# Two PSUM copies on VectorE while the pipeline fills, and the magnitude in the slot of the sign

### Which function is being tuned?

```python
def conv_ref(x, gamma, beta_bn, W, b):        # x is already layer-normed over channels
    xn = (x - mean(x)) * rsqrt(var(x) + 1e-4) * gamma + beta_bn     # statistics over all images and pixels
    m = mean(abs(xn), axis=channel)                                  # the magnitude
    y = conv3x3(sign(xn), sign(W)) + b
    return relu(y * conv3x3(m, box / 9) * mean(abs(W)))              # box filter of the magnitude

x = x + conv_ref(ln_channels(x), ...)
t = tokens(x)                                  # one token per pixel, 64 channels
n = ln(t)
combine = top2_renormalized(softmax(n @ router_w.T))                 # 8 experts
t = t + n + sum_e combine[:, e] * (gelu(n @ w1[e] + b1[e]) @ w2[e] + b2[e])
```

### What was edited?

While filling, the copy of the parts and the copy of the sums out of PSUM are done by VectorE, at the end of its slot, in place of ScalarE. In every slot the magnitude (the absolute value of the normalized chunk, on ScalarE) is taken for the chunk whose sign the same slot takes: right behind the sign while filling, and between the centring and the copy of the parts in later slots. Before, it was taken one slot later, behind the first pair of GELUs. The constants and the waits of the other engines stay as they are.

```diff
@@ -905,18 +905,22 @@
                     on(tau, j, WEIGH, gap_tanh)
                     if e:
                         gelu(tau, j, 0)
-                    on(tau, j, MAG, magnitude)
                     on(tau, j, CONV, relu)
                     if e:
                         gelu(tau, j, 1)
                     on(tau, j, SIGN, sign)
+                    if filling(7 * tau.n + j):
+                        on(tau, j, SIGN, magnitude)
                     if e:
                         gelu(tau, j, 2)
                     on(tau, j, CENT, centred)
-                    copy_parts(tau, j)
+                    if not filling(7 * tau.n + j):
+                        on(tau, j, SIGN, magnitude)
+                        copy_parts(tau, j)
                     if e:
                         gelu(tau, j, 3)
-                    copy_sums(tau, j)
+                    if not filling(7 * tau.n + j):
+                        copy_sums(tau, j)
 
             steps(act, step)
 
@@ -1183,6 +1187,26 @@
                 nc.vector.tensor_tensor(ob[:, b, :], acc_b[:, :CH], x1t[:, e.r, at(k)], ALU.add).then_inc(out_done, 1)
 
 
+
+            def copy_sums(tau, j):
+                n, runs = slots(tau, j, MAG, LOGIT)
+                if not runs:
+                    return
+                dve.wait_ge(sums_ps, n + MAG + 1)
+                wait(dve, stat_ps, n + MAG)
+                nc.vector.tensor_copy(stat[:], sums_bank(n)[0:STAT, :CH]).then_inc(stat_done, 1)
+
+            def copy_parts(tau, j):
+                n, runs = slots(tau, j, BPART, COMB)
+                if not runs:
+                    return
+                dve.wait_ge(ct_ps, n + BPART + 1)
+
+                wait(dve, cb_ps, 8 * n)
+                if peeled(n):
+                    wait(dve, beta_ps, upto(n + CONV))
+                    wait(dve, rb_ps, upto(n + NORM))
+                nc.vector.tensor_copy(ct[:, (tau.r + j + COMB) % 2, :], parts_bank(n)[0:KP, 0:CH]).then_inc(ct_done, 1)
 
             def spread8(a):
                 return a.unsqueeze(2).broadcast_to([TP, NT * 2, NE])
```

### Where does the old version spend its time?

One profiled execution on the slowest core, in us unless ns is written; L12 is line 12 of the kernel. 1 busy time (PEld: TensorE's weight loads), 2 busy tenths in 40 slices (PEclk: granted clock), 3 DMA queues, 4 the chain that ended last, 5 costly groups with the idle time before them and its releaser, 6 DMA issues.

```text
span 1744.5 us, 44808 instructions
## 1 busy us (share of the span) xinstructions
PE 1661.5 (95%) x10257; PEld 638.7 (37%) x10257; DVE 1366.4 (78%) x4983; ACT 1138.8 (65%) x2111; POOL 685.1 (39%) x2180
## 2 busy tenths in 40 slices
PE   6999948799999999999999999999999999999998
PEld 2333313233333333333333333333333333333332
DVE  3888842788888888888878888888888888778786
ACT  4666636567676666676766676666676667656554
POOL 2444402634444443444434444444343444444320
PEclk8999958899999999999999999999999999999999
DMA  5888646322222222222222222222222221110000
GB/s 163 256 258 256 226 143 175 86 74 77 75 73 79 71 77 72 74 79 71 72 78 73 79 71 72 78 70 82 68 76 76 72 80 55 44 43 17 22 23 27
DMA packets 121785, 159.74 MB, mean 92 GB/s; under 512 B 20368, under 2 KB 121216, under 8 KB 121504
## 3 DMA queue, kind: packets, MB, share of 16 engines
q1 hardware_dynamic: 120480, 155.84, 29.5%
q10 hardware_dynamic: 1024, 0.85, 0.2%
HBM read 78.64 MB, written 51.38 MB: 75 GB/s over the span
## 4 chain that ended last, share of the span: by engine, by line
PE 78%; issue 8%; POOL 5%; DVE 4%; ACT 2%; SPq 1%; POOLq 1%; DMA 1%; DVEq 0%; ACTq 0%
PE bank L716 23%; PE bank L741 20%; PE bank L646 7%; PE bank L489 6%; PE bank L727 5%; PE bank L683 4%; PE bank L504 4%; PE bank L496 4%; PE bank L738 2%; POOL rtz L1338 1%; POOL rtz L1339 1%; POOL rtz L1337 1%; PE bank L702 1%; POOL prt L1340 1%; ACT hid L899 1%
## 5 line engine op out<-in xcount | busy, mean ns | idle before, releaser
L1175 DVE TENSOR_TENSOR hs<-bank,hid 128x448 f32<-128x448 f32 x896 | 553.3, 618 | 216.4 <-ACT hid L899 213.9
L899 ACT ACTIVATE hid<-bank,b1s 128x448 f32<-128x448 f32 x896 | 519.0, 630 | 275.8 <-PE bank L716 275.5
L716 PE MATMUL bank<-u,w1s 64*128 64x448 f32 x1792 | 459.0, 589 | 8.4 <-issue 5.6
L741 PE MATMUL bank<-hs,w2s 128*64 128x448 f32 x1792 | 426.6, 552 | 0.8 <-DVE hs L1175 0.8
L1337 POOL TENSOR_TENSOR rtz<-rt 112x8 f32<-112x8 f32 x336 | 67.0, 199 | 419.7 <-DVE rt L1156 402.2
L716 PEld LDWEIGHTS bank<-u,w1s 64*128 64x128 f32 x1792 | 135.2, 185 | 222.0 <-ACT hid L899 163.5
L1390 POOL TENSOR_TENSOR x1t<-x1t,u 128x448 f32<-128x448 f32 x112 | 134.1, 1197 | 175.3 <-DVE u L1165 175.3
L741 PEld LDWEIGHTS bank<-hs,w2s 128*64 128x64 f32 x1792 | 112.3, 136 | 154.5 <-issue 126.5
L727 PE MATMUL bank<-ct,spread 64*128 64x448 bf16 x896 | 160.1, 350 | 2.2 <-DVE hs L1175 1.7
L855 ACT ACTIVATE yr<-bank,par 128x448 f32<-128x448 f32 x112 | 81.0, 723 | 114.4 <-PE bank L646 114.2
L489 PE MATMUL bank<-vt,img_mean 128*32 128x448 f32 x448 | 146.4, 580 | 5.6 <-ACT vt L848 5.1
(11 more groups left out here) (131 smaller groups left out, 2553.3 us busy)
## 6 DMA issues: line engine op xcount, KB each, us to landing
xin<-in_x_dram SPq DMA_DIRECT2D x168, 224.0 KB, 2.7
xs<-sg SPq DMA_DIRECT2D x448, 58.0 KB, 2.0
v_scratch<-x1t SPq DMA_DIRECT2D x112, 224.0 KB, 2.9
vt<-v_scratch SPq DMA_DIRECT2D x112, 224.0 KB, 2.7
out_dram<-ob SPq DMA_DIRECT2D x112, 224.0 KB, 2.0
xs<-in_x_dram SPq DMA_DIRECT2D x56, 224.0 KB, 3.5
hid<-k_spread ACTq DMA_DIRECT2D x1, 384.0 KB, 6.2
hs<-in_L_conv_W_dram SPq DMA_DIRECT2D x2, 144.0 KB, 6.2
```

The lines of the kernel that those rows point to most:

```text
L716: pe.matmul(z_b[i][:, :CH], w1s[rows, m * 128:(m + 1) * 128], u[rows, k, :], start=True, stop=True).then_inc(z_ps, 1)
L741: mm = pe.matmul(rows[i], w2s[:, m, :], hs[:, 2 * (m % 2) + i, :], start=False, stop=(m == EP - 1))
L899: nc.scalar.activation(hid[:, 2 * (m % 2) + i, :], z_b[i][:, :CH], ACT.Gelu, bias=b1s[:, m:m + 1]).then_inc(h_done, 1)
L1175: nc.vector.tensor_tensor(hs[:, h, :], cb_b[i][:, :CH], hid[:, h, :], ALU.mult).then_inc(s_done, 1)
```

### How fast was the old version?

| stretch of the span | PE busy us | VectorE | ScalarE | GpSimd | granted TensorE clock |
|---|---|---|---|---|---|
| 242.0 to 272.0 us | 23.43 | 2.37 | 17.45 | 0.36 | 0.50 |
| 272.0 to 291.0 us | 18.10 | 2.71 | 15.05 | 3.90 | 0.83 |
| 291.0 to 297.7 us | 4.80 | 2.93 | 5.02 | 3.71 | 1.00 |
| 297.7 to 337.0 us | 29.66 | 28.81 | 21.08 | 27.61 | 0.86 |
| 1000.0 to 1010.0 us (steady) | 9.89 | 8.01 | 6.86 | 4.16 | 1.00 |
| whole span, share | 95% | 78% | 65% | 39% | |

### Faster or slower?

The kernel now needs 0.82% more time.

With the change the kernel takes 1762.01 us (median of 6 runs, 1758.13 to 1763.58); before, 1747.24 us (median of 6). The ratio is 1.0082, with a 95% interval of 1.0069 to 1.0095: slower by 0.8%; the medians lie 14.8 us apart. The profiled execution took 1762.48 us, its span is 1760.7 us, 16.2 us longer than before.

What follows compares the result with a forecast made beforehand. Filling was taken as bound by a serial VectorE-GpSimd round, steady slots by TensorE. Rounds 8.75, box-filter round 1 and border about 3.5 make 13 us, less 1 for ScalarE: 1746.3 + 12 = 1758 us, range 1752.5 to 1763.

Steps and rivals of the forecast that it cites:

- a credit of 1 us for unloading ScalarE: Filling slots around 285 us: ScalarE, busy for 9.95 of 10 us, loses two copies per slot, giving 1 us back.
- the border to the expert slots: First expert matmul, at 334.36 us before, waits for the last copied sums until 339.5 us; about 3.5 of 5 us remain.
- the way to a kernel no slower: 112 steady slots: earlier magnitude saves TensorE 0.12 us each, ending near 1745 us; chances faster 0.04, same 0.05.
- the steady slots: After filling: magnitude moves ahead of the parts copy; TensorE sets the pace, ScalarE has slack, so about nothing changes.
- The ordinary rounds: Five serial filling rounds from about 291 us: each grows 1.75 us by two copies, transposes and hand-overs, 8.75 us together.
- The round with the box filter: Filling round already waiting for VectorE ahead of its transposes: grows only by the two copies, 1 us.

### Why the forecast held, and which of its terms did not

The change moved two PSUM copies of the filling stage from ScalarE to the end of VectorE's slot. The prediction was slower, 1758 us with a range of 1752.5 to 1763; measured were 1762.0 us, slower by 0.82% (0.69% to 0.95%), 1 us inside the upper end of the range. The direction and the mechanism held. Of the 4 us between forecast and result 2.2 us are one step that failed: a credit of 1 us for unloading ScalarE, where the stretch before the rounds lost 1.2 us. The rest is terms that came out larger by 0.4 to 0.9 us each.

**The main cause is the place of the copies in VectorE's order.** From 291 us on a filling round is serial: variance on VectorE, iteration on GpSimd, split on VectorE, next variance. The copies stand behind the split, and the next variance needs TensorE's transposes of the copied sums, so the copies and the transposes became links of that chain. In one round the time from the last split to the next variance grew from 0.09 to 2.22 us. The rounds and the border to the expert slots lost 14.1 of the 16.2 us by which the span grew. With the same two copies still on VectorE, but ahead of the split, where VectorE waits for GpSimd anyway, the kernel took 1748.2 us, 0.08% above before, with a 95% interval of -0.02% to 0.17%. With only the magnitude moved it took 1747.2 us, no measurable difference; so the way to a kernel no slower that the prediction named, small waits of TensorE that the earlier magnitude would remove in the steady slots, gave nothing.

**The ordinary rounds were sized about right.** Predicted were 1.75 us more in each of five rounds, for two copies, the transposes and hand-overs, 8.75 us in all. By the starts of the variances they grew by 2.13, 2.13, 1.81, 1.86 and 1.37 us, 9.3 us together. In the first, the copies began 0.44 us after the last split, in the others 0.09 to 0.25 us after it. In the second and the fourth, the transposes took 0.89 us in place of the 0.54 us that the sum used. That is TensorE's clock: where a set of transposes took 0.89 us, from 315.8 to 316.8 us, the granted clock was 0.50, the 1.2 GHz level; where it took 0.54 us, from 307.0 to 308.2 us, it was 1.00, the 2.4 GHz level. From 300 to 345 us the mean granted clock was 0.77, against 0.85 in the same stretch before, and TensorE was busy for only 31.4 of these 45 us, against 34.5 before. That the longer waits of TensorE let its clock fall fits this, but it isn't shown: the transposes behind a wait of 3.10 us took 0.54 us, those behind one of 2.83 us took 0.89 us.

**The round with the box filter** was to grow by 1 us, by the copies alone, as its transposes came behind VectorE already. It grew by 1.4 us; its transposes took 0.86 us in place of 0.51 us.

**The border to the expert slots.** The first expert matmul has to wait for the last copied sums; of a delay of 5 us there about 3.5 us were to remain. The matmul came 16.8 us later. The chain of variances ahead of it was 11.9 us late, so 4.9 us are from the border itself. Two slots on, at the mark in the third expert slot, the whole delay was 15.3 us, so 3.4 us of the border stayed.

**The credit to ScalarE is the step that failed.** The prediction took 1 us off because ScalarE was busy for 9.95 of 10 us around 290 us and would lose two copies per slot. The variance chain instead began 1.2 us later: 292.30 us in place of 291.14 us. ScalarE was full there but held up TensorE only once. Convolutions (L646) and one set of transposes of TensorE, in the kernel before and then in the kernel after:

```profile
277.78 1.63 PE L646 MATMUL bank<-xs,cw_pass 128*64 128x448 bf16 x12
...
285.07 1.34 PE L646 MATMUL bank<-xs,cw_pass 128*64 128x448 bf16 x12
...
286.68 0.54 PE L496 MATMUL bank<-ident,stat 96*112 96x96 f32 x4 [0.27 <-ACT stat L873]
...
289.29 1.34 PE L646 MATMUL bank<-xs,cw_pass 128*64 128x448 bf16 x12
...
293.17 1.34 PE L646 MATMUL bank<-xs,cw_pass 128*64 128x448 bf16 x12
```

```profile
278.09 2.45 PE L646 MATMUL bank<-xs,cw_pass 128*64 128x448 bf16 x12
...
286.57 1.34 PE L646 MATMUL bank<-xs,cw_pass 128*64 128x448 bf16 x12
...
290.45 1.34 PE L646 MATMUL bank<-xs,cw_pass 128*64 128x448 bf16 x12
```

From the second convolution on they come 3.88 us apart, with two copies per slot off ScalarE or on it, but for one gap of 4.22 us before the change, in which the transposes wait 0.27 us for ScalarE's copy of the sums. So 0.3 us came back and not 1 us, and two losses ahead of it are larger. The first is the copy itself: up to 275 us the chain is sums, copy, transposes, and there the copy is a link. TensorE's transposes, kernel before and then kernel after:

```profile
245.47 0.89 PE L496 MATMUL bank<-ident,stat 96*112 96x96 f32 x4 [0.63 <-ACT stat L873]
248.62 0.89 PE L496 MATMUL bank<-ident,stat 96*112 96x96 f32 x4 [0.63 <-ACT stat L873]
```

```profile
245.11 0.89 PE L496 MATMUL bank<-ident,stat 96*112 96x96 f32 x4 [0.71 <-DVE stat L1197]
248.34 0.89 PE L496 MATMUL bank<-ident,stat 96*112 96x96 f32 x4 [0.71 <-DVE stat L1197]
```

VectorE's copy holds TensorE 0.71 us, ScalarE's 0.63 us, and a round takes 3.23 us in place of 3.15 us; the nine rounds cost 0.7 us. The Trainium skill, page "VectorE: DVE Perf Modes", section on the TRN2 errata, has a cycle table by which a PSUM read costs VectorE 120 cycles at 0.96 GHz and ScalarE 172 at 1.2 GHz, both plus the number of columns over a multiplier of the perf mode. An estimate by that page for 448 columns, with the multiplier taken as 1, is 592 ns against 517 ns; the trace agrees on the order and has 0.62 us and 0.54 us.

The second is not the copies' doing. The first convolution took 2.45 us in place of 1.63 us and the transposes behind it 0.89 us in place of 0.54 us, and the next convolution came 1.2 us later for it. The granted clock was 0.50 from 278.0 to 280.5 us, where it was 0.79 before from 277.7 to 279.4 us. But with only the magnitude moved and both copies on ScalarE the same convolution took 2.45 us too:

```profile
276.80 2.45 PE L646 MATMUL bank<-xs,cw_pass 128*64 128x448 bf16 x12
```

Whether the magnitude's new place does this, and how, no run shows. The four parts make up the 1.2 us: 0.7 and 1.2 us lost, 0.3 us regained, and a first transpose that came 0.4 us earlier.

**The steady slots** were to change by about nothing, and they gave 0.9 us in 109 slots. That is within the scatter: from the third expert slot to the end the other kernels of this study took between 1.1 us less and 1.2 us more than the kernel before, apart from the one with the steps told of next.

**The two copies are nearly additive.** The sums alone on VectorE, behind the split, delayed the third expert slot by 9.9 us, the parts alone by 5.8 us, both by 15.3 us. Reading the totals would have misled: with the parts alone the whole kernel lost about 11.5 us, of which 5 us came in steps after the third expert slot, with an idle stretch of VectorE of about 1.4 us at each new start of the steady loop. Twenty-four small instructions ahead of the loop removed it, and the kernel then took 1752.6 us, 0.30% above before.

### What carries over to other kernels?

What an operation costs on a less busy engine can hang on its place in that engine's program order: look for the wait that the engine has anyway, and put it in front of that, not behind the link that the next round hangs on. An engine that is busy for all of a stretch isn't yet its bound; compare the period of the stretch with the serial chain of the other engines before giving credit for unloading it. When an experiment's total disagrees with the rounds it was made for, lay the two traces slot by slot and see where the difference arises.

### What did the runs show of the hardware?

Where an engine's code lies was worth 0.3% in one kernel here. Each time the loop of 14 slots starts again, in every kernel of this study, VectorE is idle for about 3 us (2.5 to 3.8 us) with "issue" as the reason. With the parts alone on VectorE a second idle of 1.4 us followed within a few instructions, four times, and moving the code by 24 instructions took it away. The Trainium skill, page "Runtime: NRT & Kernel Launch", section "Instruction fetch mechanics", says that instructions are fetched ahead in blocks and in sequence, and that a taken branch to code outside the window that is held has to wait for a fetch. The gaps of about 3 us and 1.4 us at the loop's start, and the removal of the second by a shift, agree with it; that it is the fetch that VectorE waits for isn't shown by any row.

A PSUM copy of 448 columns is reported with 0.62 us on VectorE, but the next operation behind it starts after 0.54 us; in a chain on one engine the spacing is the price. For an engine that waits for the result the reported time is: TensorE was held for 0.71 us by VectorE's copy of 0.62 us.
